# An LSTM scan on one core: joined semaphores, another order on ScalarE, wide tiles for the last quarter of the output gate, a longer TensorE loop

## The chip, the core and the metric

The kernel runs on one core of a Trainium2 chip. A core has TensorE (PE in the profile; its weight loads have a row of their own, PEld), VectorE (DVE), ScalarE (ACT), GpSimd (POOL) and SyncE (SP, which starts DMAs here). Each engine works through its own list of instructions in order and waits for the others on semaphores. The metric is the device time of one execution in microseconds (us), lower is better.

## What is computed

An LSTM over 256 time steps for 8 sequences, with 256 inputs and 256 hidden units, all in float32, and the input added to the output.

```python
xW = jnp.einsum('ntd,dk->ntk', x, Wx) + b          # (8, 256, 1024)
def step(carry, xw_t):
    prev_h, prev_c = carry
    a = xw_t + prev_h @ Wh
    i, f, o = sigmoid(a[:, :H]), sigmoid(a[:, H:2*H]), sigmoid(a[:, 2*H:3*H])
    g = jnp.tanh(a[:, 3*H:])
    next_c = f * prev_c + i * g
    next_h = o * jnp.tanh(next_c)
    return (next_h, next_c), next_h
x = x + swapaxes(scan(step, (h0, 0), swapaxes(xW, 0, 1)), 0, 1)
```

Each step needs the h of the step before it, so the 256 steps run one after another.

## The kernel before

Units lie on the 128 partitions, so the 256 units of h, of c and of each gate are two halves, numbered 0 and 1 (`c` or `to` in the code). The 8 sequences lie in the free dimension. A step computes eight blocks of 128 gate values: f, i, g and o, each for both halves, and each block sums over both halves of h.

**TensorE.** `recur(c, q, to)` (L361) adds half `c` of h times `Wh` to gate `q`, half `to`, in PSUM. It cuts the 128 output units into four column tiles of 32 (L363 to L367), so one call is four matmuls of 128x32 weights. The moving operand is h of the last four steps, 32 columns: only the newest 8 matter, the others fall on places that are overwritten later. A float32 matmul is two weight loads and two matmul instructions. One step (`step`, L370) is 16 calls, 64 matmuls, and one 128x128 matmul (L399) that computes a sixteenth of x times `Wx` for the next 16 steps. The order in a step is: from h half 0 the four blocks f, i, g of half 0 and f of half 1; then, once h half 1 is there, the same blocks from half 1; i and g of half 1; o of half 0; o of half 1; and the 128x128 matmul. Semaphores `f_done`, `ig_done`, `o_done` tell ScalarE when a block is whole. The code of four steps is the body of a loop (L440), which runs four times in each of 16 blocks of 16 steps; between blocks TensorE transposes 16 steps of h and of x (L357, L352).

**ScalarE**, unrolled over all steps (L242 to L256): sigmoid of f for half 0 (`forget`), sigmoid of i and 2g for half 0 (`enter`), f for half 1, a copy that puts the next step's x part into PSUM (`seed`), i and g for half 1, then for each half sigmoid of o (`output`) and tanh of c (`cell`).

**VectorE**, unrolled (L277 to L298): for each half f times c (`keep`), one scan instruction that forms the new c from f*c, i and g (`new_c`), and at the end o times tanh of c (`hidden`), whose result is h. `new_c` waits for two semaphores, `fc_ready` from VectorE's own `keep` and `ig_ready` from ScalarE's `enter`. An instruction carries one of these waits; the other is an instruction of its own ahead of it. `hidden` waits for `tanh_c_done`, which `cell` raises; `output` stands ahead of `cell` and raises nothing.

The order on each engine is that of the code; nothing reorders it. `BODY` (4) is three things at once: the steps in the body of the loop, the steps of h that are kept, and the pieces of `Wx` that are loaded ahead.

Of the kernel before, what the change touches and what calls it, by code (L numbers as in the profile page):

```python
# [10 lines left out]
def lstm_residual_kernel(nc, x, cond, Wx, Wh, b, out):  # L11
# [11 lines left out]
    BODY = 4  # L23
    TURNS = BLOCK // BODY
    W = BODY * N

# [18 lines left out]
    with ExitStack() as ctx:  # L45
# [11 lines left out]
        wx_piece = [sb(f"wx_piece{s}", [P, P]) for s in range(BODY)]  # L57
# [14 lines left out]
        h = sb("h", [P, NC, BODY, N])  # L72
# [12 lines left out]
        def preact(t, bank, count):  # L85
            at = N * ((t - 1) % BODY)
            return gates_ps[:, bank, 0:2 * W].rearrange("p (g w) -> p g w", w=W)[:, 0:count, at:at + N]

# [25 lines left out]
        piece_loaded = [sem(f"piece_loaded{s}") for s in range(BODY)]  # L114
# [15 lines left out]
        ig_ready = [sem(f"ig_ready{c}") for c in range(NC)]  # L130
        fc_ready = [sem(f"fc_ready{c}") for c in range(NC)]
        c_ready = [sem(f"c_ready{c}") for c in range(NC)]
        tanh_c_done = [sem(f"tanh_c_done{c}") for c in range(NC)]
# [8 lines left out]
        def _(sp):  # L142
# [6 lines left out]
            def load_piece(i):  # L149
                m, c = divmod(i % (NM * NC), NC)  # L150
                sp.dma_start(wx_piece[i % BODY][:, :], Wx[P * c:P * (c + 1), P * m:P * (m + 1)]
                             ).then_inc(piece_loaded[i % BODY], 16)
# [7 lines left out]
            for i in range(BODY):  # L160
                load_piece(i)
            sp.wait_ge(zeros_set, 1)
            sp.dma_start(y[W:P, 0, :], x_steps[0:BLOCK - BODY]).then_inc(y_loaded, 16)
            for k in range(1, NBLK):
                sp.dma_start(y[:, k, :], x_steps[BLOCK * k - BODY:BLOCK * (k + 1) - BODY]).then_inc(y_loaded, 16)
            sp.dma_start(y_last[:, :], x_steps[T - BODY:T]).then_inc(y_loaded, 16)
            for k in range(NBLK):
                for s in range(BLOCK):
                    t = BLOCK * k + s
                    if t + BODY < T:  # L170
                        sp.wait_ge(piece_done, NM + t + 1)
                        load_piece(t + BODY)
# [3 lines left out]
                    if s == 6 and k == 1:  # L176
                        sp.wait_ge(y_ready, 1)
                        sp.dma_start(out_steps[0:BLOCK - BODY], y[W:P, 0, :]).then_inc(y_stored, 16)
                    if s == 6 and k > 1:
                        sp.wait_ge(y_ready, k)  # L180
                        sp.dma_start(out_steps[BLOCK * (k - 1) - BODY:BLOCK * k - BODY], y[:, k - 1, :]
                                     ).then_inc(y_stored, 16)
            sp.wait_ge(y_ready, NBLK)
            sp.dma_start(out_steps[T - BLOCK - BODY:T - BODY], y[:, NBLK - 1, :]).then_inc(y_stored, 16)
            sp.wait_ge(y_ready, NBLK + 1)
            sp.dma_start(out_steps[T - BODY:T], y_last[:, :]).then_inc(y_stored, 16)
# [10 lines left out]
        def _(act):  # L197
# [4 lines left out]
            def seed(t, banks, done):  # L202
# [5 lines left out]
                at = N * ((t - 1) % BODY)  # L208
# [4 lines left out]
            def keep_h(group):  # L213
                for c in range(NC):
                    act.wait_ge(h_ready[c], BODY * (group + 1) + 1)
                if group % TURNS == TURNS - 1:
                    act.wait_ge(h_turned, group // TURNS + 1)
                at = BODY * ((group + 1) % TURNS)
# [261 lines left out]
```

## Time and profile before

| | us |
|---|---|
| median of 3 runs (lowest, highest) | 521.04 (520.67, 523.23) |
| the profiled execution | 521.47 |
| its span, first to last instruction | 519.7 |
| TensorE busy | 492.2 (95%) |
| ScalarE busy | 361.9 (70%) |
| VectorE busy | 300.9 (58%) |

The granted clock of TensorE is at its upper level (2.4 GHz) in all 40 slices of the page but for rounding. The kernel is a chain of 256 nearly equal steps, so it is read in one step: who waits for whom in a stretch of about two microseconds. Times in the rows are from the start of the span, rounded to 0.01 us, so a difference of two of them is good to 0.01 us. A TensorE row is drawn with the duration of its last instruction included; the start of the last one is the row's end less that duration.

### The profile page before, as it was taken

Reading aid. Unit: us, or ns where it says so; the run is one execution under the profiler, and the core shown is the slowest. Engines: PE = TensorE matmul, PEld = TensorE weight load, DVE = VectorE, ACT = ScalarE, POOL = GpSimd, SP = SyncE. Lnnn points to the kernel's source line nnn. Section 1 sums busy time; section 2 is a strip of 40 time slices with the busy share of each in tenths; the row PEclk is TensorE's granted clock in tenths of the full one; section 3 lists DMA queues with packets and bytes.
Section 4 is the critical chain, followed back from the end, with each engine's and each line's share of the span. In section 5 each row is a group of like instructions: output and inputs, shape, how many; then the busy total and the mean of one; then the engine's idle time right before and its main releaser. Section 6 shows DMA issues by size and latency. Waiting matters only on the chain.

```text
span 519.7 us, 73335 instructions
## 1 busy us (share of the span) xinstructions
PE 492.2 (95%) x33419; PEld 428.6 (82%) x33419; DVE 300.9 (58%) x1733; ACT 361.9 (70%) x2625; POOL 0.7 (0%) x6
## 2 busy tenths in 40 slices
PE   7689999999999999999999999999999999999996
PEld 7578888888888888888888888888888888888885
DVE  3455655555565555656556565655655555655554
ACT  0367776777777777777777777777776777777774
POOL 0000000000000000000000000000000000000000
PEclk9999999999999999999999999999999999999999
DMA  8411111111111111111111111111111111111110
GB/s 271 118 29 35 47 44 43 44 37 46 44 43 46 35 54 35 47 44 43 45 37 56 35 42 46 47 45 32 56 36 44 43 36 54 35 41 46 43 43 23
DMA packets 44683, 25.85 MB, mean 50 GB/s; under 512 B 4972, under 2 KB 44124, under 8 KB 44636
## 3 DMA queue, kind: packets, MB, share of 16 engines
q1 hardware_dynamic: 44204, 23.85, 16.2%
q10 hardware_dynamic: 432, 1.57, 0.9%
q14 instruction: 42, 0.34, 0.2%
q8 instruction: 5, 0.08, 0.1%
HBM read 23.31 MB, written 2.10 MB: 49 GB/s over the span
## 4 chain that ended last, share of the span: by engine, by line
PE 57%; DVE 24%; issue 8%; ACT 7%; DMA 1%; DVEq 1%; SPq 0%
PE gates_ps L365 46%; DVE states L285 12%; PE proj_ps L399 8%; DVE scan L280 7%; ACT f_gate L226 5%; DVE h L290 5%; DMA x_lead<-in_x_dram 1%; DVEq L284 1%; PE gates_ps L431 1%; ACT o_gate L234 1%; PE turn_ps L352 1%; PE turn_ps L357 1%; ACT tanh_c L238 1%; ACT scan L230 0%; DVE xproj L264 0%
## 5 line engine op out<-in xcount | busy, mean ns | idle before, releaser
L365 PEld LDWEIGHTS gates_ps<-h,wh 128*32 128x32 f32 x32768 | 333.4, 109 | 64.1 <-DVE h L290 46.8
L365 PE MATMUL gates_ps<-h,wh 128*32 128x32 f32 x32768 | 362.7, 199 | 17.1 <-DVE h L290 4.4
L226 ACT ACTIVATE f_gate<-gates_ps 128x8 f32<-128x8 f32 x512 | 91.0, 178 | 107.8 <-PE gates_ps L365 105.0
L280 DVE TENSOR_TENSOR scan<-f_gate,states 128x8 f32<-128x8 f32 x512 | 81.9, 160 | 121.4 <-ACT f_gate L226 121.1
L285 DVE TENSOR_TENSOR_SCAN states<-scan 128x24 f32<-128x24 f32 x512 | 106.5, 208 | 48.3 <-ACT scan L230 4.3
L399 PE MATMUL proj_ps<-xT,wx_piece 128*128 128x128 f32 x512 | 123.6, 323 | 2.2
L238 ACT ACTIVATE tanh_c<-states 128x8 f32<-128x8 f32 x512 | 106.2, 209 | 7.9 <-DVE states L285 2.0
L290 DVE TENSOR_TENSOR h<-o_gate,tanh_c 128x8 f32<-128x8 f32 x512 | 85.5, 167 | 35.5 <-ACT tanh_c L238 3.4
L230 ACT ACTIVATE scan<-gates_ps 128x16 f32<-128x16 f32 x512 | 99.4, 194 | 5.0 <-PE gates_ps L365 1.1
L210 ACT COPY gates_ps<-xproj 128x48 f32<-128x48 f32 x508 | 101.3, 199 | 0.0
L399 PEld LDWEIGHTS proj_ps<-xT,wx_piece 128*128 128x128 f32 x512 | 76.1, 188 | 17.3 <-issue 1.8
L234 ACT ACTIVATE o_gate<-gates_ps 128x8 f32<-128x8 f32 x512 | 88.6, 174 | 1.7
L264 DVE TENSOR_SCALAR xproj<-proj_ps,bias 128x128 f32<-128x128 f32 x129 | 45.2, 351 | 0.0
L219 ACT COPY hist<-h 128x64 f32<-128x64 f32 x63 | 15.5, 246 | 14.1 <-DVE h L290 14.1
L210 ACT COPY gates_ps<-xproj_lead 128x48 f32<-128x48 f32 x4 | 0.8, 207 | 14.5 <-DVE xproj L264 14.5
L352 PE MATMUL turn_ps<-ident,x_rows 128*128 128x128 f32 x34 | 6.5, 274 | 1.8 <-DVE xproj L264 1.8
L405 PE MATMUL gates_ps<-ident 128*128 128x128 f32 x32 | 6.7, 393 | 1.5 <-POOL ident L193 1.5
L405 PEld LDWEIGHTS gates_ps<-ident 128*128 128x128 f32 x32 | 6.2, 296 | 1.5 <-POOL ident L193 1.5
L270 DVE COPY xT<-turn_ps 128x256 f32<-128x256 f32 x17 | 7.2, 424 | 0.3 <-PE turn_ps L352 0.3
L275 DVE TENSOR_TENSOR y<-turn_ps,y 128x256 f32<-128x256 f32 x16 | 6.7, 418 | 0.0
L357 PE MATMUL turn_ps<-ident,hist 128*128 128x128 f32 x32 | 6.1, 273 | 0.0
L352 PEld LDWEIGHTS turn_ps<-ident,x_rows 128*128 128x128 f32 x34 | 4.2, 141 | 2.0 <-DVE xproj L264 2.0
(45 smaller groups left out, 33.1 us busy)
## 6 DMA issues: line engine op xcount, KB each, us to landing
wx_piece<-in_L_cond_Wx_dram SPq DMA_DIRECT2D x256, 64.0 KB, 1.9
y<-in_x_dram SPq DMA_DIRECT2D x15, 128.0 KB
out_dram<-y SPq DMA_DIRECT2D x15, 128.0 KB
x_rows<-in_x_dram SPq DMA_DIRECT2D x14, 128.0 KB
wx<-in_L_cond_Wx_dram ACTq DMA_DIRECT2D x2, 512.0 KB, 4.1
wh<-in_L_cond_Wh_dram ACTq DMA_DIRECT2D x1, 512.0 KB, 6.3
wh<-in_L_cond_Wh_dram SPq DMA_DIRECT2D x1, 512.0 KB, 6.6
x_rows<-in_x_dram SPq DMA_DIRECT2D x3, 112.0 KB
```

The lines of the kernel that those rows point to most:

```text
L210: nc.scalar.copy(gates_ps[:, banks, 0:2 * W].rearrange("p r (g w) -> p r g w", w=W)[:, :, :, at:at + N], places[:, banks, :, :]).then_inc( ...
L226: nc.scalar.activation(f_gate[:, c:c + 1, :], preact(t, 2 * c, 1), ACT.Sigmoid).then_inc(f_ready[c], 1)
L230: nc.scalar.activation(i_and_g(c), preact(t, 2 * c + 1, 2), ACT.Sigmoid).then_inc(ig_ready[c], 1)
L234: nc.scalar.activation(o_gate[:, c:c + 1, :], preact(t, 4 + c, 1), ACT.Sigmoid)
L238: nc.scalar.activation(tanh_c[:, c, :], c_of(c), ACT.Tanh).then_inc(tanh_c_done[c], 1)
L264: return nc.vector.tensor_scalar(to[:, 0:steps, at:at + N], ps[:, start * N:(start + steps) * N].rearrange("p (t n) -> p t n", n=N), GAIN[ ...
L280: nc.vector.tensor_tensor(scan_add(c)[:, 2, :], f_gate[:, c, :], c_of(c), ALU.mult).then_inc(fc_ready[c], 1)
L285: nc.vector.tensor_tensor_scan(states[:, c, :], scan[:, c, 0, :], scan[:, c, 1, :], 0.0, ALU.mult, ALU.add).then_inc(c_ready[c], 1)
L290: nc.vector.tensor_tensor(h[:, c, t % BODY, :], o_gate[:, c, :], tanh_c[:, c, :], ALU.mult).then_inc(h_ready[c], 1)
L352: last = nc.tensor.transpose(turn_ps[:, P * c:P * (c + 1)], x_rows[:, P * c:P * (c + 1)], ident[:, :])
L365: last = nc.tensor.matmul(gates_ps[U * j:U * (j + 1), bank, at:at + N * (z1 - z0)], wh[:, c, col:col + U], h[:, c, z0:z1, :].rearrange("p ...
L399: last = nc.tensor.matmul(proj_ps[:, 0:P], wx_piece[s][:, :], xT[:, c, :], start=(c == 0), stop=(c == NC - 1), skip_group_check=True)
```

## The change

1. `keep` and `enter` raise the same semaphore, `scan_ready`, and `new_c` waits for it to reach 2(t + 1). That is one wait, carried by the scan itself.
2. ScalarE does tanh of c for half 0 ahead of sigmoid of o for half 0. For half 1 the order stays: o, then tanh of c. `hidden` waits for `factors_ready`, which the later of the two raises: `output` for half 0, `cell` for half 1.
3. The two calls of `recur` for half 1 of o use tiles of 128 columns instead of 32: one matmul each instead of four.
4. `BODY` becomes 8 and is now the steps in TensorE's loop body alone; the four kept steps and four pieces are `KEPT`.

```diff
-    BODY = 4
-    TURNS = BLOCK // BODY
-    W = BODY * N
+    BODY = 8
+    KEPT = 4
+    TURNS = BLOCK // KEPT
+    W = KEPT * N
...
             def enter(t, c):
                 act.wait_ge(ig_done[c], t + 1)
-                nc.scalar.activation(i_and_g(c), preact(t, 2 * c + 1, 2), ACT.Sigmoid).then_inc(ig_ready[c], 1)
+                nc.scalar.activation(i_and_g(c), preact(t, 2 * c + 1, 2), ACT.Sigmoid).then_inc(scan_ready[c], 1)
...
                 enter(t, 1)
-                output(t, 0)
                 cell(t, 0)
+                output(t, 0).then_inc(factors_ready[0], 1)
                 output(t, 1)
-                cell(t, 1)
+                cell(t, 1).then_inc(factors_ready[1], 1)
...
                 def new_c(c):
-                    for ready in ((fc_ready, ig_ready), (ig_ready, fc_ready))[c]:
-                        dve.wait_ge(ready[c], t + 1)
+                    dve.wait_ge(scan_ready[c], 2 * (t + 1))
...
-            def recur(c, q, to, z0=0, z1=BODY):
+            def recur(c, q, to, z0=0, z1=KEPT, cols=U):
                 bank, at = PLACE[q, to] // 2, W * (PLACE[q, to] % 2) + N * z0
-                for j in range(NJ):
+                for j in range(P // cols):
...
-                recur(0, O, 1, *((1, BODY) if s == 0 else (0, s)))
-                recur(1, O, 1).then_inc(o_done[1], 1)
+                recur(0, O, 1, *((1, KEPT) if z == 0 else (0, z)), cols=P)
+                recur(1, O, 1, cols=P).then_inc(o_done[1], 1)
...
                 with pe.Fori(t0, t0 + BLOCK, BODY) as t:
                     for s in range(BODY):
                         step(t0, t, s)
```

The instructions of TensorE in the last part of a step, before. The first row begins i and g of half 1 and o of half 0 (24 matmuls), then come the two calls for o of half 1 with 8 and 32 moving columns, and the 128x128 matmul with a piece of `Wx`.

```order
L365 MATMUL gates_ps<-h,wh 32x32 [waits late_seeded]
L365 MATMUL gates_ps<-h,wh 32x32 x23
L365 MATMUL gates_ps<-h,wh 32x8 x4
L365 MATMUL gates_ps<-h,wh 32x32 x4
L399 MATMUL proj_ps<-xT,wx_piece 128x128 [waits piece_loaded1]
```

The same place now.

```order
L366 MATMUL gates_ps<-h,wh 32x32 [waits late_seeded]
L366 MATMUL gates_ps<-h,wh 32x32 x23
L366 MATMUL gates_ps<-h,wh 128x8
L366 MATMUL gates_ps<-h,wh 128x32
L401 MATMUL proj_ps<-xT,wx_piece 128x128 [waits piece_loaded1]
```

Eight matmuls became two, in the same place; a step has 59 matmuls instead of 65, and the loop's body 472 instead of 260.

ScalarE in one step, before: `scan` is where i and g go, `states` holds c.

```order
L226 ACTIVATE f_gate<-gates_ps 128x8 [waits f_done0]
L230 ACTIVATE scan<-gates_ps 128x2x8 [waits ig_done0]
L226 ACTIVATE f_gate<-gates_ps 128x8 [waits f_done1]
L210 COPY gates_ps<-xproj 128x3x2x8
L230 ACTIVATE scan<-gates_ps 128x2x8 [waits ig_done1]
L234 ACTIVATE o_gate<-gates_ps 128x8 [waits o_done0]
L238 ACTIVATE tanh_c<-states 128x8 [waits c_ready0]
L234 ACTIVATE o_gate<-gates_ps 128x8 [waits o_done1]
L238 ACTIVATE tanh_c<-states 128x8 [waits c_ready1]
```

And now.

```order
L228 ACTIVATE f_gate<-gates_ps 128x8 [waits f_done0]
L232 ACTIVATE scan<-gates_ps 128x2x8 [waits ig_done0]
L228 ACTIVATE f_gate<-gates_ps 128x8 [waits f_done1]
L212 COPY gates_ps<-xproj 128x3x2x8
L232 ACTIVATE scan<-gates_ps 128x2x8 [waits ig_done1]
L240 ACTIVATE tanh_c<-states 128x8 [waits c_ready0]
L236 ACTIVATE o_gate<-gates_ps 128x8 [waits o_done0]
L236 ACTIVATE o_gate<-gates_ps 128x8 [waits o_done1]
L240 ACTIVATE tanh_c<-states 128x8 [waits c_ready1]
```

Tanh of c for half 0 went ahead of o for half 0; the wait for `o_done1` still stands ahead of the last tanh.

VectorE in one step, before (the scan is named by its two operations here), and now:

```order
L280 TENSOR_TENSOR scan<-f_gate,states 128x8 [waits f_ready0]
L285 SCALAR_TENSOR_TENSOR states<-scan 128x24 [waits ig_ready0,fc_ready0]
L280 TENSOR_TENSOR scan<-f_gate,states 128x8 [waits f_ready1]
L285 SCALAR_TENSOR_TENSOR states<-scan 128x24 [waits fc_ready1,ig_ready1]
L290 TENSOR_TENSOR h<-o_gate,tanh_c 128x8 [waits tanh_c_done0]
L290 TENSOR_TENSOR h<-o_gate,tanh_c 128x8 [waits tanh_c_done1]
```

```order
L282 TENSOR_TENSOR scan<-f_gate,states 128x8 [waits f_ready0]
L286 SCALAR_TENSOR_TENSOR states<-scan 128x24 [waits scan_ready0]
L282 TENSOR_TENSOR scan<-f_gate,states 128x8 [waits f_ready1]
L286 SCALAR_TENSOR_TENSOR states<-scan 128x24 [waits scan_ready1]
L291 TENSOR_TENSOR h<-o_gate,tanh_c 128x8 [waits factors_ready0]
L291 TENSOR_TENSOR h<-o_gate,tanh_c 128x8 [waits factors_ready1]
```

The order is the same; each scan has one wait instead of two.

## Rows read from the trace of the kernel before

**Rows 1.** Page, part 4: the chain that ended last, shares of the span by line.

```profile
PE gates_ps L365 46%; DVE states L285 12%; PE proj_ps L399 8%; DVE scan L280 7%; ACT f_gate L226 5%; DVE h L290 5%; DMA x_lead<-in_x_dram 1%; DVEq L284 1%; PE gates_ps L431 1%; ACT o_gate L234 1%; PE turn_ps L352 1%; PE turn_ps L357 1%; ACT tanh_c L238 1%; ACT scan L230 0%; DVE xproj L264 0%
```

**Rows 2.** Timeline of ScalarE in one step: start us, length us, engine, line, operation.

```profile
286.92 0.18 ACT L226 ACTIVATE f_gate<-gates_ps 128x8 f32<-128x8 f32 x1 [0.49 <-PE gates_ps L365]
...
287.46 0.19 ACT L230 ACTIVATE scan<-gates_ps 128x16 f32<-128x16 f32 x1
287.62 0.18 ACT L234 ACTIVATE o_gate<-gates_ps 128x8 f32<-128x8 f32 x1
287.69 0.20 ACT L238 ACTIVATE tanh_c<-states 128x8 f32<-128x8 f32 x1
287.80 0.17 ACT L234 ACTIVATE o_gate<-gates_ps 128x8 f32<-128x8 f32 x1
287.99 0.21 ACT L238 ACTIVATE tanh_c<-states 128x8 f32<-128x8 f32 x1
...
288.79 0.18 ACT L226 ACTIVATE f_gate<-gates_ps 128x8 f32<-128x8 f32 x1 [0.49 <-PE gates_ps L365]
```

**Rows 3.** Timeline of VectorE in the same step.

```profile
287.13 0.17 DVE L280 TENSOR_TENSOR scan<-f_gate,states 128x8 f32<-128x8 f32 x1 [0.60 <-ACT f_gate L226]
287.37 0.21 DVE L285 TENSOR_TENSOR_SCAN states<-scan 128x24 f32<-128x24 f32 x1
...
287.75 0.21 DVE L285 TENSOR_TENSOR_SCAN states<-scan 128x24 f32<-128x24 f32 x1
...
288.23 0.17 DVE L290 TENSOR_TENSOR h<-o_gate,tanh_c 128x8 f32<-128x8 f32 x1
```

**Rows 4.** TensorE in the same step: timeline, and load count in a window.

```profile
286.28 1.30 PEld L365 LDWEIGHTS gates_ps<-h,wh 128*32 128x32 f32 x128
287.62 0.30 PEld L399 LDWEIGHTS proj_ps<-xT,wx_piece 128*128 128x128 f32 x2
...
286.28 1.41 PE L365 MATMUL gates_ps<-h,wh 128*32 128x32 f32 x128
...
286.86:287.48 0.62, 0.62 (x73) 1.00 0.16 40
```

**Rows 5.** Groups of instructions by line: busy us and mean ns of one weight load.

```profile
L365 PEld LDWEIGHTS gates_ps<-h,wh 128*32 128x32 f32 x32768 | 333.4, 109 | 64.1 <-DVE h L290 46.8 <-issue 8.3
...
L399 PEld LDWEIGHTS proj_ps<-xT,wx_piece 128*128 128x128 f32 x512 | 76.1, 188 | 17.3 <-issue 1.8
...
L417 PEld LDWEIGHTS turn_ps<-ident,cond_in 8*128 8x128 f32 x2 | 0.2, 138 | 0.0
```

**Rows 6.** Timeline of weight loads in the setup: two transposes with 8 moving columns.

```profile
8.92 0.20 PEld L417 LDWEIGHTS turn_ps<-ident,cond_in 8*128 8x128 f32 x2
```

**Rows 7.** Timeline of weight loads between two blocks of 16 steps.

```profile
298.87 0.30 PEld L399 LDWEIGHTS proj_ps<-xT,wx_piece 128*128 128x128 f32 x2
...
299.82 1.28 PEld L365 LDWEIGHTS gates_ps<-h,wh 128*32 128x32 f32 x128 [0.27 <-issue]
```

**Rows 8.** Weight loads in the loop's first pass, and the page's queue of instruction fetches.

```profile
20.74 0.21 PEld L365 LDWEIGHTS gates_ps<-h,wh 128*32 128x32 f32 x15 [0.32 <-DVE h L290]
21.98 1.13 PEld L365 LDWEIGHTS gates_ps<-h,wh 128*32 128x32 f32 x113 [1.03 <-issue]
...
23.95 0.21 PEld L365 LDWEIGHTS gates_ps<-h,wh 128*32 128x32 f32 x12 [0.51 <-DVE h L290]
25.40 1.16 PEld L365 LDWEIGHTS gates_ps<-h,wh 128*32 128x32 f32 x116 [1.24 <-issue]
...
28.69 1.20 PEld L365 LDWEIGHTS gates_ps<-h,wh 128*32 128x32 f32 x120 [1.39 <-issue]
...
q8 instruction: 5, 0.08, 0.1%
```

**Rows 9.** Weight loads of a body's last step and of the next body's first.

```profile
290.02 1.30 PEld L365 LDWEIGHTS gates_ps<-h,wh 128*32 128x32 f32 x128 [0.23 <-DVE h L290]
...
291.90 1.30 PEld L365 LDWEIGHTS gates_ps<-h,wh 128*32 128x32 f32 x128 [0.24 <-DVE h L290]
```

More of the change, by code:

```diff
@@ L56, in lstm_residual_kernel @@
         wh = sb("wh", [P, NC, 4 * HID])
-        wx_piece = [sb(f"wx_piece{s}", [P, P]) for s in range(BODY)]
+        wx_piece = [sb(f"wx_piece{s}", [P, P]) for s in range(KEPT)]
         b_in = sb("b_in", [NM, P])
@@ L113, in lstm_residual_kernel @@
         y_loaded = sem("y_loaded")
-        piece_loaded = [sem(f"piece_loaded{s}") for s in range(BODY)]
+        piece_loaded = [sem(f"piece_loaded{s}") for s in range(KEPT)]
         y_stored = sem("y_stored")
@@ L129, in lstm_residual_kernel @@
         f_ready = [sem(f"f_ready{c}") for c in range(NC)]
-        ig_ready = [sem(f"ig_ready{c}") for c in range(NC)]
-        fc_ready = [sem(f"fc_ready{c}") for c in range(NC)]
+        scan_ready = [sem(f"scan_ready{c}") for c in range(NC)]
         c_ready = [sem(f"c_ready{c}") for c in range(NC)]
-        tanh_c_done = [sem(f"tanh_c_done{c}") for c in range(NC)]
+        factors_ready = [sem(f"factors_ready{c}") for c in range(NC)]
         h_ready = [sem(f"h_ready{c}") for c in range(NC)]
@@ L159, in _ @@
             load_window(1)
-            for i in range(BODY):
+            for i in range(KEPT):
                 load_piece(i)
             sp.wait_ge(zeros_set, 1)
-            sp.dma_start(y[W:P, 0, :], x_steps[0:BLOCK - BODY]).then_inc(y_loaded, 16)
+            sp.dma_start(y[W:P, 0, :], x_steps[0:BLOCK - KEPT]).then_inc(y_loaded, 16)
             for k in range(1, NBLK):
-                sp.dma_start(y[:, k, :], x_steps[BLOCK * k - BODY:BLOCK * (k + 1) - BODY]).then_inc(y_loaded, 16)
-            sp.dma_start(y_last[:, :], x_steps[T - BODY:T]).then_inc(y_loaded, 16)
+                sp.dma_start(y[:, k, :], x_steps[BLOCK * k - KEPT:BLOCK * (k + 1) - KEPT]).then_inc(y_loaded, 16)
+            sp.dma_start(y_last[:, :], x_steps[T - KEPT:T]).then_inc(y_loaded, 16)
             for k in range(NBLK):
@@ L242, in _ @@
             for t in range(T):
-                if t and t % BODY == 0:
-                    keep_h(t // BODY - 1)
+                if t and t % KEPT == 0:
+                    keep_h(t // KEPT - 1)
                 forget(t, 0)
@@ L370, in step @@
             def step(t0, t, s):
+                z = s % KEPT
                 pe.wait_ge(h_ready[0], t + (s + 1))
@@ L397, in step @@
                     pe.wait_ge(xT_ready, t0 + 2 * BLOCK)
-                pe.wait_ge(piece_loaded[s], 4 * t + 16)
-                last = nc.tensor.matmul(proj_ps[:, 0:P], wx_piece[s][:, :], xT[:, c, :], start=(c == 0), stop=(c == NC - 1),
+                pe.wait_ge(piece_loaded[z], 4 * t + 16 * (s // KEPT + 1))
+                last = nc.tensor.matmul(proj_ps[:, 0:P], wx_piece[z][:, :], xT[:, c, :], start=(c == 0), stop=(c == NC - 1),
                                         skip_group_check=True)
```

54 lines of the change are left out of this document (27 added, 27 removed).

## The prediction

> **What bounds the kernel now.** The chain that ended last runs through TensorE's gate matmuls, VectorE's scan and ScalarE's gates [rows 1], so no engine's busy time is the bound: one step's round trip is, 256 times. I therefore read one undisturbed step, engine by engine [rows 2 to 4]. Sigmoid of f starts at 286.92 and again at 288.79, so the period is 1.87 us (1.875 below, from 291.90 - 290.02 = 1.88 beside it [rows 9]). The end of the round matters most. The last scan starts at 287.75 and ends at 287.96 [rows 3]; tanh of c for half 1 starts at 287.99; h of half 1 starts at 288.23, 0.24 later, and ends at 288.40; sigmoid of f of the next step follows 0.39 after that. Sigmoid of o for half 1 starts at 287.80, 0.11 behind a tanh, because ScalarE was busy and not because its matmuls were late. These end as follows [rows 4, 5]: the last narrow weight load starts at 287.58 - 0.11 = 287.47, its matmul (0.20 long) at 287.49. The 16 loads of o's half 1 come at the pace of 73 in 0.62 us, 8.5 ns each, so o of half 0 has its last matmul 0.13 earlier, at 287.36; ScalarE takes that block at 287.62, 0.26 after the matmul's start. By the same 0.26, o of half 1 could be taken at 287.75. It is needed at 287.92 (a sigmoid takes 0.07 before the tanh behind it starts, 287.62 to 287.69). So **it has 0.17 us of slack**.
>
> **The joined semaphores.** Each scan loses one wait instruction. The first starts 0.07 after f*c ends (287.30 to 287.37), the second 0.10 after i and g (287.65 to 287.75); VectorE's instructions with one wait start 0.03 after what they wait for (f at 287.10, f*c at 287.13). So c comes 0.04 us (half 0) and 0.06 to 0.07 (half 1) sooner. Alone that would shorten the period by 0.06, which is 15 us in 256 steps. The floor is nothing, if other work then ends last.
>
> **Tanh ahead of o, half 0.** c of half 0 can be taken at 287.58 + 0.03 = 287.61 now and at 287.57 then, o at 287.62; both are needed, and the two orders end within 0.05 us of each other. h of half 1 ends the step, so this is worth nothing by itself. For half 1 the order stays, so tanh, h, and with it the next step's second half of matmuls, stand behind the wait for o_done1.
>
> **The wide tiles.** This term decides. Sixteen narrow loads with their matmuls, 16 x 8.5 = 136 ns, are replaced by four wide ones: two calls, two loads each. What a wide load costs is read from the 128x128 matmul behind the step: two loads span 0.30 us, each 0.188 long [rows 4, 5], so they start 0.11 apart (0.108 below), although no matmul is in flight at the first. The lengths agree: a wide load is 79 ns longer than a narrow one. There is also a gap ahead of the first wide load: the last narrow one starts at 287.47, the wide one at 287.62, 0.15 later, although the sequencer's other work fits in it. I take it as the array finishing narrow tiles before it takes a wide one, and it then moves with the first wide load. So: last narrow load 287.33, first wide 287.48, fourth 287.80, its matmul one load later at 287.91, block taken 0.26 later at 288.17. That is 0.42 later than 287.75, of which 0.17 was slack. Tanh starts at 288.24 instead of 287.99, and **the step takes 0.25 us longer**; the sooner c is of no use, because it waits for o. TensorE isn't the bound in this: its wide loads shift the 128x128 matmul by 0.29, to end near 288.2, and the first matmuls of the next step, which need 0.27, must only be done when h of half 1 arrives, now near 288.65.
>
> Bounds of this term. Least: no gap moves, the first wide load starts at 287.34; the block is taken at 288.03 and the step takes 0.11 longer. Most: matmul and load of one wide tile don't overlap, which I bound by one round of the narrow pace, 4 x 8.5 = 34 ns per tile, so 0.10 more: 0.35 longer.
>
> **Between the blocks** TensorE itself is the chain: 128x128 matmul, four transposes and the next step's loads follow one another from 298.87 to 299.82 [rows 7]. There its extra 0.28 us counts whole, 15 times.
>
> **The loop of eight.** Half of the branches inside a block go. They cost nothing visible: the first step of a body, at 291.90, begins 1.88 us after its predecessor like any other, since TensorE then stands 0.24 us for h anyway [rows 9]. Without that cover a branch costs at most the 0.27 that TensorE stands at a block's end, behind two of them [rows 7]; 32 fewer are then 9 us at most. Against that the code is loaded on its first pass. In the first pass TensorE stands 1.03, 1.24 and 1.39 us with nothing to wait for [rows 8], 3.66 together. Between the first two stops lie 113 + 2 + 12 loads and as many matmuls, 254 instructions and a few others: a block of 256 (16 KB: five packets, 0.08 MB). From one stop's end to the next is 3.42 us (21.98 to 25.40), where computing the block takes 1.8. The new body, 472 x 4 = 1,888 instructions and some 25 more, passes seven such borders instead of three: each 3.42 less the 2.27 in which the new step (236 instructions and a few others in 2.12 us) computes a block: 7 x 1.15 = 8, less 3.7, **+4 us** once.
>
> **The sum**, against the profiled execution of 521.47 us: 241 steps x 0.249 = 60.0, 15 block ends x 0.28 = 4.2, first pass 4: 589.7. The median of the runs is 0.43 below that execution, so **589**. With the least step it is 521.5 + 26.8 + 4.2 + 5 = 558, with the most 241 x 0.35 + 15 x 0.38 + 3 = 93 more, 614.
>
> **The rivals.**
> (a) *The eight-step body doesn't stay in TensorE's instruction store.* The old body starts about 34 instructions ahead of a border (one step is 260, the first stop comes 30 later, 290 - 256), and the setup code is the same now. So the new loop lies in nine blocks: 34, seven whole ones, and some 80. The rows show no more than that the old five or six stay: five fetches in a run of 64 passes. If two of the nine share a place, each of the 32 passes fetches both again: the first behind the branch, 3.4 us less the 0.5 until its code is late, the other 1.15 as above, 4.0 x 32 = 129 us, total 718. If each of the nine pushes out the next, it is 2.9 + 8 x 1.15 = 12 us a pass, near 975. For it: nine blocks against five, and 3.4 us a block. Against it: nothing shows where the store ends.
> The Trainium skill ("Advanced Engine Details and Errata", ISA Cache) gives TensorE 128 KB in lines of 16 KB, which is eight; by that page this rival holds. "Runtime: NRT & Kernel Launch" (Instruction fetch mechanics) calls crossing a block mostly hidden; here the rows show 1.03 to 1.39 us for it, so I go by the rows.
> (b) *Not slower: wide loads fit into the slack.* If a load of 128 columns that feeds only 32 or fewer costs what the setup's loads do, 0.20 - 0.14 = 0.06 apart [rows 5, 6], and no gap moves, o of half 1 is taken at 287.85, below 287.92. Then the joined semaphores decide: period 1.815, -14.5 us, block ends +2, first pass +6, total 515. The turn is at 0.17 us of delay: without the gap 0.08 us a wide load, with it 0.045. Against it: those rows are transposes, the 0.108 is of the same kind of load as here.
> (c) *Same*: loads near 0.08 without the gap, the delay eats what the semaphores bring, 521.
>
> **How the numbers follow.** The forecast (558 to 614) gets 0.51, (a) 0.28 with two blocks and 0.07 with all, (b) 0.10, (c) 0.04. The range 552 to 725 holds the forecast and the milder (a), 0.79; a range for the forecast alone is 552 to 616. Faster by over 0.5%, about what a measurement of this kernel can tell from no change: 0.10; within it 0.04; slower 0.86.
>
> **What would show it.** In the changed profile: the two wide calls' loads 0.11 apart with the 0.15 gap ahead of them and none ahead of the 128x128 matmul; sigmoid of o for half 1 starting about 0.1 us or more after the last scan's end, with an idle time that TensorE's matmuls end; scans 0.03 after their last input; a period of 2.12. Rival (a) shows as instruction packets through the whole run instead of five, and stops of TensorE by "issue" in every pass. The forecast is wrong if o of half 1 is taken before the last scan has ended, or if the gap stays ahead of the 128x128 matmul, which would bring the period near 1.99.

## The result and the profile after

The changed kernel takes **1113.93 us** (median of 4 runs, 1111.75 to 1121.97) against 521.69 us of the kernel before beside it (520.67 to 523.23): 2.1375 times as long, 95% interval 2.1254 to 2.1496. Forecast were 589 us and a range of 552 to 725. The forecast, its range and the milder form of rival (a) are all out; what came is nearest to the harsher form of (a), which had a chance of 0.07 and a price of 975 us. How long TensorE's clock stays at its lower level near the start of a run differs between executions of one kernel, and where a time below has a wide range, that is why.

The page of the changed kernel says which rival it was. First the granted clock in tenths (40 slices), then the queue of instruction fetches (packets, MB, share), the chain that ended last by engine and by line, and the costliest group of weight loads.

```profile
PEclk9555555555555555555555555555555555555555
...
q8 instruction: 318, 5.21, 2.2%
...
PE 81%; issue 18%; DMA 1%; DVE 0%; SPq 0%; DVEq 0%
...
L366 PEld LDWEIGHTS gates_ps<-h,wh 128*32 128x32 f32 x29696 | 676.5, 160 | 291.1 <-issue 270.2
```

Three things differ from before. The instruction queue moved 318 packets of 16 KB where it moved 5 [rows 8]. "Issue", time in which TensorE waits for nothing that the profile shows, is 18% of the chain (8% on the page before), and 270 us of idle time stand ahead of weight loads for that reason, where it was 8 us [rows 5]. And the clock that TensorE is granted is at its lower level (1.2 GHz) in all slices but the first. 318 is 32 passes of the loop times ten, less two: its nine blocks, and one packet more, are fetched anew each time round.

TensorE's weight loads show it in order of time. The first pass (start us, length us, in brackets the idle time before and what ended it):

```profile
19.98 0.33 PEld L366 LDWEIGHTS gates_ps<-h,wh 128*32 128x32 f32 x27 [0.16 <-DVE h L291]
21.85 1.46 PEld L366 LDWEIGHTS gates_ps<-h,wh 128*32 128x32 f32 x89 [1.54 <-issue]
...
25.29 1.39 PEld L366 LDWEIGHTS gates_ps<-h,wh 128*32 128x32 f32 x80 [1.15 <-issue]
...
28.86 1.30 PEld L366 LDWEIGHTS gates_ps<-h,wh 128*32 128x32 f32 x72 [1.29 <-issue]
...
32.53 1.74 PEld L366 LDWEIGHTS gates_ps<-h,wh 128*32 128x32 f32 x63 [1.43 <-issue]
...
36.35 1.82 PEld L366 LDWEIGHTS gates_ps<-h,wh 128*32 128x32 f32 x55 [0.50 <-issue]
...
49.24 0.40 PEld L366 LDWEIGHTS gates_ps<-h,wh 128*32 128x32 f32 x19 [3.56 <-issue]
52.33 2.35 PEld L366 LDWEIGHTS gates_ps<-h,wh 128*32 128x32 f32 x97 [2.69 <-issue]
```

Each border between two blocks of code costs 1.15 to 1.54 us as long as the clock is up, against 1.03 to 1.39 on the old first pass [rows 8]. The borders come 8 or 9 loads later in each step (27, 36, 44, ...), so a block of 256 instructions is 1.07 steps. From 36.35 on the stops inside the loop shrink to half a microsecond and less, since the clock has fallen (at 33 us) and the work of a block takes longer. At 49.24 the loop has branched back to its start, and there the first pass should have been the last one to pay: instead TensorE stands 3.56 us, does 19 loads, which is all that lies of the loop in its first block, and stands 2.69 us more. Eight passes later it is the same:

```profile
321.53 0.39 PEld L366 LDWEIGHTS gates_ps<-h,wh 128*32 128x32 f32 x19 [3.48 <-issue]
324.33 2.36 PEld L366 LDWEIGHTS gates_ps<-h,wh 128*32 128x32 f32 x97 [2.41 <-issue]
...
327.35 2.67 PEld L366 LDWEIGHTS gates_ps<-h,wh 128*32 128x32 f32 x116 [0.22 <-issue]
```

The 0.22 us ahead of a step there is no fetch: at the lower clock it stands in a run without fetches too (below, the stops without the fetches), and some 55 of the 270 us are gaps of this size. From 49.24 to 321.53 a pass takes (321.53 - 49.24) / 8 = 34.0 us. The fall of the clock, by stretches (start:end, length, TensorE busy, instructions, granted clock, DMA share, GB/s):

```profile
20.00:30.00 10.00, 6.35 (x353) 1.00 0.14 39
30.00:100.00 70.00, 56.70 (x1926) 0.52 0.08 22
100.00:300.00 200.00, 164.02 (x5544) 0.50 0.09 24
...
900.00:1109.00 209.00, 169.18 (x5678) 0.50 0.09 23
```

### The profile page after: what moved, and what is told of

The parts are those of the page before. It is cut to its first block, busy times and chain, and to the rows that moved or that the text cites. A ratio compares the mean times of both kernels' runs of the same rounds, so it can differ in the third digit from the quotient of the medians.

```text
span 1109.9 us, 66583 instructions
## 1 busy us (share of the span) xinstructions
PE 907.3 (82%) x30347; PEld 809.3 (73%) x30347; DVE 318.6 (29%) x1733; ACT 361.2 (33%) x2625; POOL 0.7 (0%) x6
## 4 chain that ended last, share of the span: by engine, by line
PE 81%; issue 18%; DMA 1%; DVE 0%; SPq 0%; DVEq 0%
PE gates_ps L366 66%; PE proj_ps L401 13%; PE turn_ps L353 1%; PE turn_ps L358 1%; DMA x_lead<-in_x_dram 1%; PE gates_ps L433 0%; PE gates_ps L407 0%; DVE xproj L266 0%; PE proj_ps L433 0%; SPq L156 0%; PE turn_ps L414 0%; PE turn_ps L433 0%; DVE xproj_lead L266 0%; DVE xT L272 0%; DVE y L277 0%
## 5 line engine op out<-in xcount | busy, mean ns | idle before, releaser
L366 PE MATMUL gates_ps<-h,wh 128*32 128x32 f32 x29696 | 746.8, 247 | 194.3 <-issue 192.3
L366 PEld LDWEIGHTS gates_ps<-h,wh 128*32 128x32 f32 x29696 | 676.5, 160 | 291.1 <-issue 270.2
L401 PE MATMUL proj_ps<-xT,wx_piece 128*128 128x128 f32 x512 | 197.0, 488 | 0.0
L401 PEld LDWEIGHTS proj_ps<-xT,wx_piece 128*128 128x128 f32 x512 | 138.9, 331 | 0.0
L212 ACT COPY gates_ps<-xproj 128x48 f32<-128x48 f32 x508 | 103.8, 204 | 0.0
L353 PE MATMUL turn_ps<-ident,x_rows 128*128 128x128 f32 x34 | 10.6, 414 | 1.8 <-DVE xproj L266 1.8
L358 PE MATMUL turn_ps<-ident,hist 128*128 128x128 f32 x32 | 10.1, 421 | 0.0
L353 PEld LDWEIGHTS turn_ps<-ident,x_rows 128*128 128x128 f32 x34 | 7.3, 225 | 2.0 <-DVE xproj L266 2.0
L358 PEld LDWEIGHTS turn_ps<-ident,hist 128*128 128x128 f32 x32 | 7.1, 230 | 0.0
```

Of the source, the lines that this page charges most:

```text
L212: nc.scalar.copy(gates_ps[:, banks, 0:2 * W].rearrange("p r (g w) -> p r g w", w=W)[:, :, :, at:at + N], places[:, banks, :, :]).then_inc( ...
L353: last = nc.tensor.transpose(turn_ps[:, P * c:P * (c + 1)], x_rows[:, P * c:P * (c + 1)], ident[:, :])
L366: last = nc.tensor.matmul(gates_ps[cols * j:cols * (j + 1), bank, at:at + N * (z1 - z0)], wh[:, c, col:col + cols], h[:, c, z0:z1, :].rear ...
L401: last = nc.tensor.matmul(proj_ps[:, 0:P], wx_piece[z][:, :], xT[:, c, :], start=(c == 0), stop=(c == NC - 1), skip_group_check=True)
```

## The experiments

Three questions had to be told apart: is it the loop of eight, or the wide tiles; if the loop, is it the number of blocks that its code touches, or its place; and is the low clock a cause of its own. In the kernels below a block is 256 instructions.

### The body of four steps, all else as changed

```diff
-    BODY = 8
+    BODY = 4
```

> The changed kernel with four steps in TensorE's loop body instead of eight; all else as changed. Theory A (the time went into fetching TensorE's code again in every pass, and the clock fell with the stops that this made): a few instruction packets, the clock at its upper level, and 521 us plus what the wide tiles cost by the prediction, 0.25 us in each of 241 steps and 0.28 at 15 block ends, so 580 to 590 us, period 2.12. Rival B (the wide tiles themselves hold TensorE up so much that its clock falls): over 800 us with the clock near its lower level. Rival C (the wide tiles fit into the slack): 505 to 515 us.

Measured: 588.85 us median (574.84 to 604.77, 4 runs). So the loop of eight alone costs 525 us by the medians, 539 against the shortest run. TensorE's stretches in this run:

```profile
25.00:73.00 48.00, 47.05 (x1700) 0.51 0.08 23
73.00:300.00 227.00, 227.00 (x12638) 1.00 0.14 39
```

No code is fetched after the first pass (4 packets), yet the clock is low from 25 to 73 us, from the first pass on, and there a step takes 3.233 us; from 73 us on it takes 2.104. The four runs' mean clocks are 0.912 to 0.992, the longest time with the lowest; so I compare periods, and 575 us, the run with 0.992, is near what the wide tiles and the new order take without that stretch.

The step is the one that was forecast. Weight loads of the second half's o, then ScalarE and VectorE behind them:

```profile
300.24 0.52 PEld L366 LDWEIGHTS gates_ps<-h,wh 128*128 128x128 f32 x4
```

```profile
300.91 0.18 ACT L236 ACTIVATE o_gate<-gates_ps 128x8 f32<-128x8 f32 x1 [0.30 <-PE gates_ps L366]
300.98 0.20 ACT L240 ACTIVATE tanh_c<-states 128x8 f32<-128x8 f32 x1
```

```profile
300.44 0.21 DVE L286 TENSOR_TENSOR_SCAN states<-scan 128x24 f32<-128x24 f32 x1
...
301.22 0.17 DVE L291 TENSOR_TENSOR h<-o_gate,tanh_c 128x8 f32<-128x8 f32 x1 [0.41 <-ACT tanh_c L240]
```

Four wide loads in 0.52 us, 0.11 apart; the last narrow load starts 0.15 ahead of the first (300.09); o of half 1 now starts 0.26 after the last scan has ended (300.65 to 300.91), and TensorE's matmuls end its wait; before, it had started 0.16 ahead of that end [rows 2, 3].

### The loop's place, and eight blocks instead of nine

Both only lengthen the warm-up ahead of the loop (outside it); a matmul of it is four instructions.

```diff
-            warm_up(4)
+            warm_up(13)      # e2
+            warm_up(15)      # e3
```

> The changed kernel with nine more warm-up matmuls ahead of everything, 36 instructions, so that the loop begins 4 to 6 instructions ahead of a border between blocks of 256 instructions instead of 40; it still lies in nine blocks. Theory A (nine blocks of 16 KB don't stay in TensorE's instruction store): about 1,110 us as before the padding, some 318 instruction packets, lower clock. Rival D (the fetches come from the length of the body, 1,914 instructions, wherever it lies): the same, so this run is the pair of the next one.

> Two warm-up matmuls more than in the run with nine, eight instructions, so that both loops begin just behind a border and lie in eight blocks. The work in the loop is the same. Theory A with a store of eight blocks: fetches on the first pass alone, clock at its upper level, 585 to 595 us (the wide tiles' 0.25 us a step and one pass of fetching). Rival D (length decides, or the store is smaller than eight blocks): about 1,110 us again.

Measured: 1112.95 us (1111.02 to 1115.59; 2.1322 times before, 2.1258 to 2.1387) and 999.29 us (996.87 to 1004.63; 1.9156, 1.9083 to 1.9229). Packets on the instruction queue, first of the run with nine blocks and then of the one with eight:

```profile
q8 instruction: 318, 5.21, 2.2%
```

```profile
q8 instruction: 287, 4.70, 2.1%
```

The first block's share of the loop was made smaller in the first run, and nothing came of it: a stop is paid for a block, not for its length. The run with nine blocks has one pass with the clock at its upper level, its first. The clock, one of its borders, the branch, and sigmoid of f at the start of the first pass and of the second:

```profile
20.00:47.00 27.00, 16.29 (x829) 1.00 0.12 30
```

```profile
35.99 1.30 PEld L366 LDWEIGHTS gates_ps<-h,wh 128*32 128x32 f32 x73 [1.00 <-issue]
...
48.27 0.13 PEld L366 LDWEIGHTS gates_ps<-h,wh 128*32 128x32 f32 x1 [4.22 <-issue]
50.97 2.58 PEld L366 LDWEIGHTS gates_ps<-h,wh 128*32 128x32 f32 x115 [2.57 <-issue]
```

```profile
19.16 0.18 ACT L228 ACTIVATE f_gate<-gates_ps 128x8 f32<-128x8 f32 x1
...
51.79 0.18 ACT L228 ACTIVATE f_gate<-gates_ps 128x8 f32<-128x8 f32 x1 [6.98 <-PE gates_ps L366]
```

The pass takes 32.6 us; its seven borders cost 1.24, 1.49, 1.34, 1.40, 1.00, 1.15 and 1.04. The mean pass of that run, nearly all at the lower clock, takes 34.1. The run with eight blocks has its first pass at the upper clock too, 29.5 us against 30.4 in the mean.

The second run was a miss for the theory that eight blocks stay: one packet a pass less (287 is 32 times nine, less one), one stop at the branch instead of two, 115 us less, and still all fetched again. Nine packets for eight blocks means that one more is fetched in each pass than the loop has; the block behind the loop is the candidate (the next section bears it out), and eight and that one are nine again.

### Seven blocks, eight blocks, and the same tiles with a body of four

To get the loop of eight into seven blocks it has to be shorter. I took the o tiles of the first half wide as well (which costs time of its own), and then padded.

```diff
                 for c in range(NC):
-                    last = recur(c, O, 0)
+                    last = recur(c, O, 0, cols=P)
...
-            warm_up(4)
+            warm_up(16)      # e5 alone
...
-    BODY = 8
+    BODY = 4                 # e7 alone
```

> The changed kernel with the o tiles of the first half wide as well (128x128), which makes the loop body of eight steps shorter (1,722 instead of some 1,840 instructions), and with 12 more warm-up matmuls ahead of the loops, so that both loops lie in exactly seven blocks of 256 instructions; with the block behind them that makes eight. Theory (the store holds eight blocks; the loop of eight blocks lost because the block behind it was fetched too): the code is fetched on the first pass alone, under 20 packets on the instruction queue in the whole run, no stops from the second pass on, granted clock back at 1.00 after some 30 us, the same period as the same tiles with a body of four steps, 640 to 700 us. Rival (the store holds fewer than eight, somewhere between the six that stayed in the kernel before and the nine here): some 8 packets a pass, 250 or more in all, granted clock 0.50, 950 to 1050 us.

> The same instructions without the 12 warm-up matmuls: both loops lie in eight blocks, nine with the one behind. Both theories: fetched anew each pass as the changed kernel with 11 more warm-ups was (999 us, 287 packets), so 270 to 290 packets, granted clock 0.50, 950 to 1050 us. Against the run with seven blocks this is the price of one block more, with the same instructions in the loop.

> The same tiles with TensorE's loop body of four steps, as before: no code is fetched after the first pass. The four wide loads of the first half's o (0.108 us apart, 0.43 us) stand where sixteen narrow loads stood (8.5 ns apart, 0.14 us), and the second half's o, which in the body of four with one half wide was what the step waited for, comes 0.30 us later: period 2.104 + 0.30 = 2.40 us, 640 to 680 us. If the loads of the first half find cover, the period stays 2.10 and the time 590.

Measured: seven blocks 702.97 us (665.84 to 717.98), eight blocks 1160.68 us (1157.97 to 1162.78; 2.2183 times before, 2.211 to 2.2255), body of four 678.4 us (647.03 to 690.12). The instruction queue and TensorE's stretches of the run with seven blocks, then the queue of the run with eight:

```profile
q8 instruction: 7, 0.11, 0.1%
```

```profile
30.00:210.00 180.00, 178.88 (x4884) 0.51 0.07 20
210.00:700.00 490.00, 490.00 (x21569) 1.00 0.12 35
```

```profile
q8 instruction: 286, 4.69, 1.7%
```

This is the cleanest pair of the study: the same loop, twelve more warm-up matmuls ahead of it, and 458 us less by the medians (495 by the shortest run with seven, 665.84), because the code lies in seven blocks and not in eight. With seven the loop is fetched once, the clock comes back, and the period is 2.392 us, exactly that of the body of four with the same tiles. The expected 2.40 and the 640 to 680 us of that body came too. With seven blocks the 640 to 700 us were just missed, since the clock came back at 210 us and not after some 30. The run with eight blocks took 110 us more than I had written, since its steps at the lower clock are 3.874 us long, and I had taken over the 999 us of shorter ones.

The Trainium skill ("Runtime: NRT & Kernel Launch", Instruction fetch mechanics) describes the store as first in, first out, refilled in blocks of 16 KB, with 128 KB on TensorE, which is eight. These runs agree: seven stay, and a cycle of nine through eight places in that order finds nothing left. The packets' times show the eight as well. In the first pass of the changed kernel eight packets start between 18.99 and 44.96 us, one to a block, and they come 1.1 to 1.3 us after the first loads of a block (21.85, 25.29, 28.86, 32.53, 36.35 and 43.66 us; the packets 22.95, 26.45, 29.96, 33.66, 37.49 and 44.96); the last comes while the ninth block runs, so it is the block behind the loop. The counts then come out whole: 318 is 8 + 31 x 10, 287 is 8 + 31 x 9, 286 is 7 + 31 x 9. With seven blocks the packets are those of the second to the seventh block (the second packet, at 25.89 us, opens the border at 28.29, some 505 instructions into the loop, behind its second block), and one in the loop's last step of the first pass (46 to 48 us):

```profile
q8 instruction: 1, 0.02, 3.4%
```

By the same count it is the block behind the loop, and it is not fetched again. So seven blocks and the one behind stay together, which is eight, and eight blocks and the one behind don't.

### The stops without the fetches

```diff
+            for e in range(T // 8):                                    # GpSimd
+                pool.wait_ge(h_ready[1], 8 * e + 9)
+                nc.gpsimd.memset(scratch[:, :], 0.0).then_inc(stop, 8)
...
-                with pe.Fori(t0, t0 + BLOCK, BODY) as t:               # TensorE, BODY = 4
-                    for s in range(BODY):
-                        step(t0, t, s)
+                with pe.Fori(t0, t0 + BLOCK, 8) as t8:
+                    with pe.Fori(t8, t8 + 8, BODY) as t:
+                        for s in range(BODY):
+                            step(t0, t, s)
+                    pe.wait_ge(stop, t8 + 8)
```

> The changed kernel with a body of four steps (588.85 us, clock at its upper level from 73 us on), and behind every eighth step TensorE waits for a memset of GpSimd of some 5 to 6 us that starts when that step's h is there; no code is fetched after the first pass. It puts a stop like the one at the loop's end of the changed kernel in the same place, without its cause. If the stops are what holds TensorE's clock at its lower level, the granted clock stays at 0.50 to the end, a step takes 3.23 us as in the stretch at 0.51 of the run with a body of four, and the time is 32 x (8 x 3.23 + 6) = 1000 us or near it. If the fetches themselves held it (or the stops don't suffice), the clock goes back to 1.00 and the time is 589 + 32 x 6 = 780 us at most.

Measured: 1042.74 us (1040.8 to 1051.38; 1.9929 times before, 1.9869 to 1.9989), with 4 instruction packets. One stop, and two stretches:

```profile
174.54 0.55 PEld L406 LDWEIGHTS proj_ps<-xT,wx_piece 128*128 128x128 f32 x2
181.35 2.62 PEld L371 LDWEIGHTS gates_ps<-h,wh 128*32 128x32 f32 x116 [6.26 <-issue]
...
184.62 2.58 PEld L371 LDWEIGHTS gates_ps<-h,wh 128*32 128x32 f32 x116 [0.22 <-issue]
```

```profile
100.00:600.00 500.00, 407.20 (x14547) 0.50 0.07 20
620.00:1040.00 420.00, 343.44 (x12296) 0.50 0.07 20
```

A step behind a stop is 6.05 us longer than another (median); 32 of them are 194 us. The kernel without them takes 575 to 605, so some 245 to 275 us are the clock: 3.233 us instead of 2.104 in nearly every step (it came back once, from 603 to 620 us). So the stops suffice to hold the clock at its lower level; the fetches aren't needed for it. I read the low clock of the changed kernel as held by its stops, of about the same size and distance (3.48 and 2.41 us in 34.0, against 6.26 in 32). What makes the clock fall at first is not shown: in the runs with tanh moved and with the semaphores alone (below) it had fallen at 17 to 18 us, ahead of the loop's first stop.

### The chain through the second half's o

```diff
-                output(t, 1)
-                cell(t, 1).then_inc(factors_ready[1], 1)
+                cell(t, 1)
+                output(t, 1).then_inc(factors_ready[1], 1)
```

(With a body of four. For half 0 nothing is changed.)

> The changed kernel with a body of four steps (period 2.104 us), and on ScalarE tanh of the second half of c ahead of the sigmoid of the second half's o, which then raises the last factor's semaphore. Theory as forecast (the second half's o comes too late, and o, tanh, h stand one behind the other on the path): the last link starts 0.07 us earlier (tanh follows o by 0.07 us there), period 2.03 us. Rival (TensorE itself is the bound with the wide tiles: in the run with a body of four its loads follow one another with no idle time, 1.68 us of gate loads and 0.42 us of the projection's in every step, and the next step's loads for h of the second half would start at 301.38 us, when h is there at 301.39): period 2.10 us as before, h is there earlier and waits, no change of the time beyond that of the clock's first stretch (575 to 605 us).

Measured: a period of 2.036 us instead of 2.104 at the upper clock, 573.43 us (571.79 to 594.1; 1.0967 times before, 1.0928 to 1.1007). 0.068 us sooner in each step: the path does run o, tanh, h, as the prediction had it. The rival deserved its run, since a timeline of weight loads with no idle time looks like an engine that is the bound. Here the wait for h of half 1 lies inside a group of loads (x116), where the view doesn't show it: in the run with a body of four one load of the group starts 0.10 us behind the one ahead of it, at 301.44, when h is there at 301.39, and the others some 0.01. At the lower clock the move changes nothing, 3.233 us a step with and without it.

### The joined semaphores with and without the new order

The first is the changed kernel with a body of four and all tiles narrow. The second, besides, puts o of half 0 ahead of its tanh again, as before.

```diff
-                recur(0, O, 1, *((1, KEPT) if z == 0 else (0, z)), cols=P)
-                recur(1, O, 1, cols=P).then_inc(o_done[1], 1)
+                recur(0, O, 1, *((1, KEPT) if z == 0 else (0, z)))
+                recur(1, O, 1).then_inc(o_done[1], 1)
...
-                cell(t, 0)                                       # e10 alone
-                output(t, 0).then_inc(factors_ready[0], 1)
+                output(t, 0)
+                cell(t, 0).then_inc(factors_ready[0], 1)
```

> The kernel before with the joined semaphores and tanh ahead of o for half 0 alone: narrow tiles, four steps in the body. By the prediction's own term the second scan starts 0.06 us sooner and nothing else ends later, so the period is 1.815 instead of 1.875: 505 to 509 us. If the wait instruction was hidden behind other work: 521 us.

> The kernel before with the joined semaphores alone: narrow o tiles, a body of four steps, and ScalarE's order as before (o of the first half ahead of its tanh). Against the joined semaphores with tanh ahead of o (504.27 us, period 1.815): theory of the forecast (tanh ahead of o is worth nothing, all of the gain is the second scan's earlier start): the same period of 1.815 us and 504 to 506 us. Rival (the order carries part of the gain): a period between 1.82 and 1.875 us, 507 to 520 us.

Measured: 504.27 us (502.81 to 506.42; 0.9663 times before, 0.9626 to 0.9699) with a period of 1.815; and 511.96 us (511.06 to 515.19; 0.9804, 0.9775 to 0.9834) with a period of 1.838. **The first is faster than both kernels of this case.** The rival of the second run was right: the order carries 7.7 us of the gain. One step of ScalarE and VectorE, in the run with both:

```profile
310.33 0.18 ACT L228 ACTIVATE f_gate<-gates_ps 128x8 f32<-128x8 f32 x1 [0.49 <-PE gates_ps L366]
...
310.88 0.19 ACT L232 ACTIVATE scan<-gates_ps 128x16 f32<-128x16 f32 x1
310.99 0.21 ACT L240 ACTIVATE tanh_c<-states 128x8 f32<-128x8 f32 x1
311.11 0.27 ACT L236 ACTIVATE o_gate<-gates_ps 128x8 f32<-128x8 f32 x2
...
311.30 0.45 DVE L291 TENSOR_TENSOR h<-o_gate,tanh_c 128x8 f32<-128x8 f32 x2
```

and in the run with the semaphores alone:

```profile
311.74 0.18 ACT L228 ACTIVATE f_gate<-gates_ps 128x8 f32<-128x8 f32 x1 [0.52 <-PE gates_ps L366]
...
312.28 0.19 ACT L232 ACTIVATE scan<-gates_ps 128x16 f32<-128x16 f32 x1
312.44 0.18 ACT L236 ACTIVATE o_gate<-gates_ps 128x8 f32<-128x8 f32 x1
312.52 0.20 ACT L240 ACTIVATE tanh_c<-states 128x8 f32<-128x8 f32 x1
...
312.75 0.41 DVE L291 TENSOR_TENSOR h<-o_gate,tanh_c 128x8 f32<-128x8 f32 x2
```

In the second, o of half 0 starts 0.16 behind the instruction ahead of it, because its matmuls aren't done (their semaphore is raised at 312.42, and o starts at 312.44), and tanh stands behind it. In the first, tanh starts 0.11 behind that instruction, in the time in which ScalarE would have waited. So h of half 0 starts 0.97 us after f instead of 1.01. h of half 1 comes no sooner (0.45 long against 0.41 for the pair).

### The loop of eight with narrow tiles

The kernel of 504.27 us with a body of eight.

```diff
-    BODY = 4
+    BODY = 8
```

> The loop body of eight steps with all tiles narrow: the kernel of 504.27 us (joined semaphores, tanh ahead of o, narrow tiles) with TensorE's body of eight steps instead of four. The inner loop has 2,106 instructions and lies in ten blocks of 256, so eleven are fetched a pass. A step of it takes 1.815 us at the upper clock, and the first step after the first pass's stops took 2.57 us at the lower. Theory (a pass lasts as long as its fetches, which follow one another 3.4 to 3.6 us apart, but for the one at the branch that comes with its neighbour; the work hides under them): ten times 3.55 us is 35.5 us, and 32 passes and the 20 us ahead of them 1130 to 1180 us, longer than the changed kernel's 1114 though its step is shorter, and some 350 instruction packets (32 x 11 - 2). Rival (the time is the work at the lower clock and stops of the size seen in the changed kernel, 6.2 us at the loop's branch and some 0.35 us at a border): 8 x 2.57 + 9 x 0.35 + 6.2 = 29.9 us a pass, some 980 us. That the loop of eight is harmless with narrow tiles would show as 504 us.

Measured: 1187.14 us (1178.85 to 1189.04; 2.268 times before, 2.255 to 2.281): just above the 1130 to 1180 of the theory that a pass lasts as long as its fetches, and far from the rival's 980. The packets on the page, and some loads of one pass:

```profile
q8 instruction: 318, 5.21, 1.8%
```

```profile
307.28 0.39 PEld L366 LDWEIGHTS gates_ps<-h,wh 128*32 128x32 f32 x19 [2.91 <-issue]
309.92 1.58 PEld L366 LDWEIGHTS gates_ps<-h,wh 128*32 128x32 f32 x109 [2.25 <-issue]
...
313.34 1.62 PEld L366 LDWEIGHTS gates_ps<-h,wh 128*32 128x32 f32 x113 [0.74 <-issue]
...
317.36 1.68 PEld L366 LDWEIGHTS gates_ps<-h,wh 128*32 128x32 f32 x116 [1.31 <-issue]
```

Its step is shorter than the changed kernel's, its stops are longer, and the sum is larger, as its loop lies in ten blocks. But there were ten packets a pass, not the eleven that I had written; without the short pair at the branch, (1187 - 20) / 32 = 36.5 us are 3.65 us for each. The one packet more than the loop has blocks, seen with nine and with eight, was not there with ten, and no two packets come closer than 2.9 us in this run. The packets' times suggest why: 318 is 8 + 31 x 10 here too, the tenth block holds only 8 loads, begun at 339.86 us, and the next packet, at 341.00, is already that of the loop's first block. So the loop seems to branch back before the block behind it is asked for. No run tested that.

## Why the prediction was wrong

**The failed step is the term for the loop of eight, +4 us once: the code was taken to stay after its first pass, and rival (a), by which it does not, was weighed wrongly.** What came in its place is a fetch of the whole loop in each of 32 passes, 17 us a pass. The prediction had the mechanism, the nine blocks in the right place (each later pass stops after 19 loads, so there is a small first block, as counted) and a page that speaks of eight; it then gave 0.28 to a store in which two of nine push each other out and 0.07 to the one in which all do. No row was behind that order of the two. The run with seven blocks against the run with eight shows nothing between: 7 packets or 286, so that all of the loop is fetched again as soon as it is one block too long. The argument against it, that nothing in the rows shows where the store ends, was true and was taken as if it spoke for room: a run of six blocks that stay bears out six, and not nine. The Trainium skill ("Advanced Engine Details and Errata", ISA Cache), by which nine don't fit, was right: seven blocks and the one behind the loop stay, eight and the one behind don't.

**The price of the harsher case was too low**: 12 us a pass were forecast. Without fetches a pass at the upper clock would have been 8 x 2.104 and half of the 0.37 that a block's end adds, 17.0 us; the changed kernel's is 34.0, so 17 us were paid. At the upper clock, to which the forecast's prices belong, the first pass of the run with nine more warm-up matmuls gives 32.6 against 16.8 (no block end lies in it), so 15.8. Its seven borders cost 1.00 to 1.49 us, 8.7 together, against 1.15 each: that term was nearly right. **The branch is the term that was mis-sized.** 2.9 us and one border of 1.15 were taken for it; 4.22 and 2.57 came there, 3.48 and 2.41 in the rows of the changed kernel. The first block holds only 19 loads (1 in the run with more warm-up), and the second is waited for as well, because its packet starts late: in the changed kernel the first block's starts at 317.65 us, its loads at 321.53, and the second block's packet at 322.02.

The trace can be said in a simpler way: **a pass lasts as long as its fetches**, and work hides under them. 3.65 us a packet with ten in the narrow loop; here 34.0 us with ten, two of which come close together at the branch. A block with 19 loads of work in it costs a fetch like any other; the forecast took a full block's work off each. Where the work itself is longer than that, it sets the pass, but for the branch: with steps of 3.874 us and nine packets it took 35.7 us, of which eight steps are 31.0.

**The clock's fall was not in the prediction at all.** It is worth 1.13 us a step where nothing hides it (3.233 - 2.104): 245 to 275 us in the run with stops alone. In the changed kernel the fetches hide nearly all of it: at the lower clock a block's work is 1.07 x 3.233 = 3.46 us, about the 3.57 from one packet to the next, so the stops at borders shrink from 1.15 to 1.54 us to half a microsecond and less as the work grows. The one pass at the upper clock, 32.6 us, is 1.5 shorter than the mean of its run, and passes at the lower clock take 32.9 to 35.3 in the changed kernel. So some 50 us of 1114 are the clock, by that one pass (and 0.9 us a pass by the one with eight blocks); there was no run with this loop at the upper clock throughout.

**The other steps**, by the runs without the loop of eight:
- *The wide tiles* went as worked out: the gap of 0.15, the loads 0.11 apart, none ahead of the 128x128 matmul, o late, tanh and h behind it. Period 2.104 against 2.12, a step 0.23 longer than before against 0.25. Beside the narrow tiles with the same semaphores and order (1.815, 504.27 us) it is 0.29 longer, some 70 us in all. Moving tanh off that path gave back 0.068 (forecast for that run 0.07).
- *The block ends* cost 0.19 more (2.474 us against 2.28), not 0.28; so TensorE's extra time did not count whole there. Why was not looked at.
- *The sum* of 589 for these terms looks met by the 588.85 us of the body of four, but in part by chance: 16 us of the profiled run (590.4) are 14 steps at the lower clock, which the sum doesn't have. The undisturbed run, 574.84, is 10 below the 585 that the sum gives without the eight-step loop, of which the step's 0.02 makes 5 and the block ends 1; the rest is open.
- *The joined semaphores*: 0.06 us a step was right for semaphores and order together (1.875 to 1.815), and 0.037 is what the semaphores gave alone.
- *Tanh ahead of o* was put at nothing, since h of half 1 ends the step. That was the error: the next step's first loads need h of half 0, it came 0.04 sooner, and 7.7 us came of it. As soon as the second scan was earlier, h of half 0 was late next.
- *The loop of eight's first pass*: stops of 1.15 to 1.54 us at the forecast places, against 1.15. That pass was priced about right, but it was not the last one to pay.

## What to carry to other kernels

Count the blocks of 256 instructions that a loop touches, where it begins and ends included, and the one behind it, before you lengthen its body: here seven and the one behind stayed and eight did not, and a loop that is one block too long pays for every block, every time round, some 3.6 us each. Moving the loop by 48 instructions of other code was worth 458 us. Where a rule says what lies beyond the range that a trace has shown, "the trace shows no limit" is not evidence against it; and stops of TensorE are to be priced with what its clock does meanwhile, where nothing hides it.

## What the runs showed of the hardware

- From one instruction packet to the next it was 3.57 us in the changed kernel (median; 283 of 317 between 3.3 and 5.0), and 4.4 us behind the block of which the loop uses 19 loads. The Trainium skill ("Runtime: NRT & Kernel Launch", Instruction fetch mechanics) calls the crossing of a border mostly hidden; at the upper clock 1.00 to 1.54 us of it were not.
- In the runs that fetch the loop once, other than the kernel before, the granted clock fell to 0.50 at 17 to 32 us, shortly ahead of the loop's first pass or in it. It came back 7 us later with joined semaphores, new order and narrow tiles, 14 with the semaphores alone, 48 with the body of four, 58 with the o tiles of the first half wide as well, 109 with tanh moved, 177 with seven blocks; with a stop of 6.26 us behind every eighth step it came back once in 1040 us, for 17 us.
- With the body of four a step is 1.54 times as long at half of TensorE's clock (3.233 against 2.104). The chain o, tanh, h that sets it at the upper clock does not set it there: with tanh moved it is 2.036 at the upper and 3.233 at the lower.
